# Routed rows in expert buckets: tiles of 128 slots, plain writes of the outputs

## The diff under test

Each batch's rows are written to DRAM as soon as it is routed: every expert has a bucket of 2048 rows, the place in it comes from two small products per batch, and GpSimd writes each row three times, once per choice, by indirect transfers. A row carries its values, its three places and its token. A tile has 128 slots; the first 12 tiles are the first 128 rows of each bucket, with the expert fixed in the program, and 47 more take expert and rows from tables that VectorE makes after the third tile. The destination of an output row, choice times 2048 plus token, is found on VectorE from what the row carries; the outputs are written plainly, and rows that hold no token are skipped by the bounds check. The last stage loads three arrays and adds them. The stores of rows by batch, the zeroing of the two arrays and the slot tables go. TensorE's output products are 15 of 256 columns per tile.

```diff
-HALF = 128
-SLOTS = 2 * HALF
-TILES = B * S * TOPK // SLOTS + E - 1
+SLOTS = 128
+CAP = B * S
+ROW = 2 * D + 8
+MORE = B * S * TOPK // SLOTS - 1
+TILES = E + MORE
+FAR = float(1 << 20)
...
-        def load_sums(eng, p):
...
+        def load_choice(eng, c):
+
+            eng.wait_ge(y_ready, TILES)
+            for i, s in enumerate(scattered):
+                eng.wait_ge(s, 16 * len(range(i, TILES, YS)))
             for q in range(4):
-                src = acc_dram[p][q * QB * S:(q + 1) * QB * S].rearrange("(b p) f -> p b f", p=S)
-                eng.dma_start(acc_s[p][:, q * QB:(q + 1) * QB, :], src).then_inc(acc_loaded[q], 16)
...
-                if has(b - 2):
-                    wait_alone(sp, hi2_ready, b - 1)
-                    wait_alone(sp, lo2_ready, b - 1)
-                    sp.dma_start(xn2_dram[bass.ds((b - 2) * S, S)], xn2hl[:]).then_inc(xn2_stored, 16)
...
-                if has(b, 0, B + 1):
-                    for a in acc_dram:
-                        sp.dma_start(a[bass.ds(b * HALF, HALF)], zeros).then_inc(zeros_stored, 16)
...
+            def dispatch(b, par):
+
+                wait_alone(pool, hi2_ready, b + 1)
+                wait_alone(pool, lo2_ready, b + 1)
+                wait_alone(pool, tok_ready, b + 1)
+                wait_alone(pool, pos_ready, 2 * b + 2)
+                for c in range(TOPK):
+                    g.indirect_dma_start(out=bucket_dram,
+                                         out_offset=bass.IndirectOffsetOnAxis(ap=pos_i[:, par, c:c + 1], axis=0),
+                                         in_=xpay[:, par, :].bitcast(I32), in_offset=None, bounds_check=E * CAP - 1,
+                                         oob_is_err=False).then_inc(dispatched[par], 16)
+
...
-            def gather(t, par):
-
-                wait_alone(pool, gathered[par], (t - par) * 16)
-                g.tensor_tensor(gidx[par][:], idx_tab[:, bass.ds(t * 2, 2)], zero_i[:], ALU.add).then_inc(gidx_ready, 1)
-                wait_alone(pool, gidx_ready, t + 1)
-
-                wait_alone(pool, xg_turned, t - 1)
-                for h in range(2):
-                    g.indirect_dma_start(out=xg[:, par, h].rearrange("p h f -> p (h f)"), out_offset=None,
-                                         in_=xn2_dram.rearrange("r h f -> r (h f)"),
-                                         in_offset=bass.IndirectOffsetOnAxis(ap=gidx[par][:, h:h + 1], axis=0),
-                                         bounds_check=B * S + HALF - 1, oob_is_err=False).then_inc(gathered[par], 16)
-
...
-            def scatter(t, par):
-
-                for h in range(2):
-                    wait_alone(pool, scattered[h], t * 16)
-                g.tensor_tensor(sidx[par][:], idx_tab[:, bass.ds(t * 2, 2)], zero_i[:], ALU.add).then_inc(sidx_ready, 1)
-                wait_alone(pool, sidx_ready, t + 1)
-                for h in range(2):
-                    wait_alone(pool, y_ready, 2 * t + h + 1)
-                    g.indirect_dma_start(out=acc_dram[h],
-                                         out_offset=bass.IndirectOffsetOnAxis(ap=sidx[par][:, h:h + 1], axis=0),
-                                         in_=y[:, par, h, :], in_offset=None, bounds_check=B * S + HALF - 1,
-                                         oob_is_err=False, compute_op=ALU.add).then_inc(scattered[h], 16)
...
+            def gather(t):
+
+                buf = t % XGS
+                if t >= XGS:
+                    pool.wait_ge(xg_turned, t - XGS + 1)
+                    pool.wait_ge(dest_ready, t - XGS + 1)
+                g.indirect_dma_start(out=xg_pay[:, buf, :].bitcast(I32), out_offset=None, in_=bucket_dram,
+                                     in_offset=bass.IndirectOffsetOnAxis(ap=idx_tab[:, t:t + 1], axis=0),
+                                     bounds_check=E * CAP - 1, oob_is_err=False).then_inc(gathered[buf], 16)
+
+            def scatter(t):
+
+                pool.wait_ge(dest_ready, t + 1)
+                pool.wait_ge(y_ready, t + 1)
+                g.indirect_dma_start(out=y_dram,
+                                     out_offset=bass.IndirectOffsetOnAxis(ap=dest[:, t % YS:t % YS + 1], axis=0),
+                                     in_=y[:, t % YS, :], in_offset=None, bounds_check=TOPK * B * S - 1,
+                                     oob_is_err=False).then_inc(scattered[t % YS], 16)
...
+            pool.wait_ge(xg_set, 1)
+            for s in dispatched:
+                pool.wait_ge(s, 48 * B // 2)
+            pool.wait_ge(table_made, made("idx_first"))
+            for t in range(XGS):
+                gather(t)
+            for t in range(TILES):
+                if t + XGS == E:
+                    pool.wait_ge(table_made, made("idx_more"))
+                if t + XGS < TILES:
+                    gather(t + XGS)
+                scatter(t)
 
...
+            def place(b, par, step):
+
+                if step == 0:
+                    dve.wait_ge(prefixed, b + 1)
+                    wait_some(dve, pos_ready, 2 * b)
+                    v.tensor_tensor(ohp[:], onehot[:, bass.ds(b, 1)].squeeze(1),
+                                    misc_b[:, D:D + E].unsqueeze(1).to_broadcast([128, TOPK, E]),
+                                    ALU.mult).then_inc(ohp_ready, 1)
+                else:
+                    wait_alone(dve, hi2_ready, b + 1)
+                    wait_alone(dve, ohp_ready, b + 1)
+                    v.tensor_reduce(xpay[:, par, D:D + TOPK], ohp[:], AX.X, ALU.add).then_inc(pos_ready, 1)
+                    wait_alone(dve, pos_ready, 2 * b + 1)
+                    v.tensor_scalar(pos_i[:, par, :], xpay[:, par, D:D + TOPK], 0.0, None, ALU.add).then_inc(pos_ready, 1)
 
...
-            step("prefix", v.scalar_tensor_tensor(prefix, base.unsqueeze(1).to_broadcast([128, B, E]), float(SLOTS),
-                                                  prefix_ps, ALU.mult, ALU.add))
-            after("prefix")
-            tt("oh_val", oh_val, onehot[:], prefix.unsqueeze(2).to_broadcast([128, B, TOPK, E]), ALU.mult)
...
-            step("pos_i", v.tensor_scalar(pos_i, pos, 0.0, None, ALU.add))
...
-                tt(f"at_tile_{h + 1}", at_tile[:, k], iota_s[:, 0:2 * TILES].unsqueeze(1).to_broadcast([128, CH // 2, 2 * TILES]),
-                   tile_of[:, k].unsqueeze(2).to_broadcast([128, CH // 2, 2 * TILES]), ALU.is_equal)
-            for h in range(2):
-                k = slice(h * CH // 2, (h + 1) * CH // 2)
-                tt(f"at_slot_{h + 1}", at_slot[:, k, :], iota_s.unsqueeze(1).to_broadcast([128, CH // 2, HALF]),
-                   slot_of[:, k].unsqueeze(2).to_broadcast([128, CH // 2, HALF]), ALU.is_equal)
...
+            tt("inval", inval_first, row_at[:], cnt_ps, ALU.is_ge)
+            after("inval")
+            step("own_first", v.scalar_tensor_tensor(own[:, 0:E], inval_first, FAR, row_at[:], ALU.mult, ALU.add))
+            step("idx_first", v.scalar_tensor_tensor(idx_tab[:, 0:E], inval_first, FAR, row_at[:], ALU.mult, ALU.add))
...
+            def tables():
+                dve.wait_ge(iotas_set, 2)
+                tt("more_cmp", more_cmp, cnt.unsqueeze(2).to_broadcast([128, E, 15]),
+                   step_at.unsqueeze(1).to_broadcast([128, E, 15]), ALU.is_gt)
+                after("more_cmp")
+                step("more", v.tensor_reduce(more, more_cmp, AX.X, ALU.add))
+                tt("tri", tri, iota_e[:].unsqueeze(2).to_broadcast([128, E, E]),
+                   iota_e[:].unsqueeze(1).to_broadcast([128, E, E]), ALU.is_ge)
+                after("tri")
+                tt("tri_more", tri, tri, more.unsqueeze(1).to_broadcast([128, E, E]), ALU.mult)
+                after("tri_more")
+                step("end", v.tensor_reduce(end, tri, AX.X, ALU.add))
...
+                step("idx_more", v.scalar_tensor_tensor(idx_tab[:, E:TILES], base_u, row_of[:], e_u, ALU.add, ALU.add))
...
+            def destination(t, n):
+
+                pay = xg_pay[:, n % XGS, D:D + TOPK + 1]
+                wait_alone(dve, gathered[n % XGS], (t - n % XGS) * (16 // XGS) + 16)
+                wait_some(dve, hit_summed, t)
+                v.scalar_tensor_tensor(hit[:], pay[:, 0:TOPK], own[:, bass.ds(t, 1)], choice_off[:],
+                                       ALU.is_equal, ALU.mult).then_inc(hit_ready, 1)
+                wait_alone(dve, hit_ready, t + 1)
+                wait_some(dve, dest_ready, t)
+                v.tensor_reduce(hit_sum[:], hit[:], AX.X, ALU.add).then_inc(hit_summed, 1)
+                wait_alone(dve, hit_summed, t + 1)
+                if not (isinstance(t, int) and t < YS):
+                    wait_alone(dve, scattered[n % YS], (t - n % YS) * (16 // YS))
+                v.tensor_scalar(dest[:, n % YS:n % YS + 1], hit_sum[:], pay[:, TOPK:TOPK + 1], FAR,
+                                ALU.add, ALU.add).then_inc(dest_ready, 1)
+
+            def output(t, n, par):
+
+                e = expert_of(dve, t)
+                if isinstance(t, int) and t < E:
```

(157 more changed lines are left out.)

300 lines of the change are left out of this document (133 added, 167 removed).

## What the kernel has to compute

```python
# x: (16, 128, 256) f32, ctx the same shape, klen: 16 integers
ln = layernorm(x)
qh = ln.reshape(16, 8, 16, 256)                # batch, head, head size, position
kh = vh = ctx.reshape(16, 8, 16, 256)
s = SCALE * log(klen)[:, None, None, None]
attn = softmax(s * einsum('bhdq,bhdk->bhqk', qh, kh), axis=-1)
x = x + einsum('bhqk,bhdk->bhdq', attn, vh).reshape(16, 128, 256)

h = layernorm(x)                               # 2048 tokens of 256
probs = softmax(h @ Wr + br)                   # 12 experts
top_vals, top_idx = top_k(probs, 3)
ew = softmax(top_vals)
out = 0
for e in range(12):
    sel = top_idx == e
    w_e = sum(where(sel, ew, 0)) / max(sel.sum(), 1)
    y = relu(h @ w1[e] + b1[e]) @ w2[e] + b2[e]      # 256 -> 640 -> 256
    out = out + sel.any(-1)[..., None] * (w_e * y)
phi = sigmoid(relu(out.mean(axis=1) @ Wp1 + bp1) @ Wp2 + bp2)
out = out * (1 - 0.8 * (phi > 0.7))
return x + out
```

## Baseline

| | |
|---|---|
| time, median of 3 runs | 628.02 us (626.77 to 628.55) |
| span of the profiled execution | 626.7 us |
| PE busy | 468.4 us (75%) |
| PEld (weight load) busy | 265.4 us (42%) |
| DVE (VectorE) busy | 385.2 us (61%) |
| ACT (ScalarE) busy | 282.9 us (45%) |
| POOL (GpSimd) busy | 325.2 us (52%) |
| chain that ended last | DMA 26%, issue 20%, DVE 18%, PE 14%, POOL 13% of the span |

### One profiled run, no edit

One profiled execution on the slowest core, in us unless ns is written; L12 is line 12 of the kernel. 1 busy time (PEld: TensorE's weight loads), 2 busy tenths in 40 slices (PEclk: granted clock), 3 DMA queues, 4 the chain that ended last, 5 costly groups with the idle time before them and its releaser, 6 DMA issues.

```text
span 626.7 us, 14199 instructions
## 1 busy us (share of the span) xinstructions
PE 468.4 (75%) x3820; PEld 265.4 (42%) x3821; DVE 385.2 (61%) x787; ACT 282.9 (45%) x562; POOL 325.2 (52%) x377
## 2 busy tenths in 40 slices
PE   0587888777789896028998888889888888888060
PEld 0122333333333333026766666566665566665020
DVE  4759898998999675985554444444444434444134
ACT  2277776767766453004444443344433444333001
POOL 4145444445553113456666766666667666664403
PEclk9999888999989899557999999999999999999675
DMA  6777776877884311302234333333333343333374
GB/s 203 219 217 191 211 228 191 227 204 215 228 229 127 112 60 51 111 18 77 43 60 67 59 59 59 60 65 60 58 63 62 59 67 57 60 62 41 54 248 134
DMA packets 75383, 72.32 MB, mean 115 GB/s; under 512 B 7519, under 2 KB 69915, under 8 KB 75227
## 3 DMA queue, kind: packets, MB, share of 16 engines
q1 hardware_dynamic: 58747, 50.47, 27.9%
q0 software_dynamic: 13440, 18.36, 18.1%
q10 hardware_dynamic: 3168, 3.15, 1.5%
HBM read 45.54 MB, written 26.35 MB: 115 GB/s over the span
## 4 chain that ended last, share of the span: by engine, by line
DMA 26%; issue 20%; DVE 18%; PE 14%; POOL 13%; SPq 4%; POOLq 2%; ACT 1%; DVEq 1%; ACTq 0%
DMA acc<-prob,sidx 19%; POOL prob L516 6%; PE bank L1051 5%; POOL acc L529 5%; DVE negm L718 3%; PE bank L1025 2%; DVE att L785 2%; PE bank L1036 2%; DMA qkop<-negmT 2%; DMA qkop<-acc 2%; DVE prob L841 2%; POOL sidx L525 1%; PE bank L1163 1%; SPq L334 1%; DVE mixed L706 1%
## 5 line engine op out<-in xcount | busy, mean ns | idle before, releaser
L662 ACT ACTIVATE hid<-bank,b1T 128x256 f32<-128x256 f32 x175 | 78.4, 468 | 158.9 <-PE bank L1163 156.1
L529 POOL DMA_INDIRECT acc<-prob,sidx x70 | 112.0, 1600 | 50.6 <-issue 40.6
L1163 PE MATMUL bank<-prob,w1s 128*128 128x256 f16 x1050 | 122.3, 275 | 10.3 <-issue 9.7
L954 DVE TENSOR_TENSOR mixed<-hid,wstage 128x768 f16<-128x768 f32 x70 | 58.0, 828 | 115.0 <-ACT wstage L670 115.0
L1179 PE MATMUL bank<-w2s,wstage 128*128 x350 | 115.8, 380 | 5.7 <-issue 3.9
L1163 PEld LDWEIGHTS bank<-prob,w1s 128*128 x1050 | 100.4, 98 | 28.2 <-issue 15.5
L516 POOL DMA_INDIRECT prob<-xn,gidx x70 | 77.0, 1100 | 47.3 <-issue 40.9
L718 DVE TENSOR_REDUCE negm<-bank 128x2 f16<-128x512 f32 x128 | 85.1, 676 | 24.1 <-PE bank L1025 22.2
L1181 PE MATMUL bank<-w2s,mixed 128*128 x350 | 95.4, 273 | 0.0
L590 ACT ACTIVATE prob<-bank 128x512 f32<-128x512 f32 x128 | 75.5, 590 | 35.3 <-PE bank L1036 34.2
L1025 PE MATMUL bank<-qkop 64*128 64x256 f16 x256 | 54.6, 299 | 28.3 <-DVE negm L718 13.8
(11 more groups left out here) (155 smaller groups left out, 582.0 us busy)
## 6 DMA issues: line engine op xcount, KB each, us to landing
wstage<-L_ffn_w SPq DMA_DIRECT2D x24, 640.0 KB, 4.8
qkop<-qk_parts SPq DMA_DIRECT2D x64, 128.0 KB, 4.1
acc<-hid SPq DMA_DIRECT2D x34, 128.0 KB, 3.4
qk_parts<-parts SPq DMA_DIRECT2D x16, 256.0 KB, 3.2
qk_parts<-parts SPq DMA_DIRECT2D x32, 128.0 KB, 2.7
ctx_k<-ctx SPq DMA_DIRECT2D x16, 128.0 KB, 2.9
ctx_v<-ctx SPq DMA_DIRECT2D x16, 128.0 KB, 2.8
xn<-xn2hl SPq DMA_DIRECT2D x16, 128.0 KB, 3.3
```

The lines of the kernel that those rows point to most:

```text
L529: g.indirect_dma_start(out=acc_dram[h], out_offset=bass.IndirectOffsetOnAxis(ap=sidx[par][:, h:h + 1], axis=0), in_=y[:, par, h, :], in_of ...
L662: a.activation(hid[:, c, :], bank[c][:, 0:SLOTS], ACT.Relu, bias=b1T[:, bass.ds(e, 1), c], scale=1.0 / WS).then_inc(hid_ready, 1)
L954: v.tensor_tensor(hid_lo[:, par, first_c:last_c, :], hid[:, first_c:last_c, :], hid_hi[:, par, first_c:last_c, :], ALU.subtract).then_inc( ...
L1163: mm = t.matmul(dst, w1s[:, bass.ds(e, 1), wp, k, c * 128:(c + 1) * 128].squeeze(1), xT[:, par, xp * KC + k, :], start=(i == 0), stop=(i = ...
```

## Expected

The prediction took GpSimd to pace the tile loop before, and TensorE and GpSimd about equally after, at 4.3 us a tile. It summed 628 - 44 - 18 + 5 + 6 + 7 = 584 us, range 563 to 612.

## On the chip

The edit cost 10.2% of the run time.

| | before | after |
|---|---|---|
| time, median | 628.28 us (626.77 to 630.06) | 693.25 us (689.53 to 694.43) |
| ratio, 95% interval | | 1.102 (1.098 to 1.107) |
| span of the profiled execution | 626.7 us | 691.4 us |
| PE busy | 468.4 us | 512.9 us |
| DVE busy | 385.2 us | 391.4 us |

A forecast was written before the change was run, and what follows sets the result against it.

The forecast's parts named there:

- The attention stage: Three bucket writes per batch, about 1.6 us each, enter GpSimd's queue ahead of the sum and normalisation: plus 6 us.
- The bytes that it set against each other: Attention stage: the bucket writes' 399 KB a batch replace 384 KB of stores and zeros.
- The tiles: Tile loop: 59 halved tiles at 4.3 us, 254 us, against 35 at 8.5 us, 298: minus 44 us.
- the term of the thirty products: Within a 128-slot tile's 4.3 us on TensorE: thirty products of 128 columns take 1.85 us.
- The strongest way to the other side: 128-column products cost nearly as much as 256-column ones: tile 5.6 us, loop 330, kernel about 660; slower given 0.05.
- The stretch between the stages: Slot comparisons and their products go, later tiles' tables move behind the first tiles: hidden products about 18 us sooner.
- The late tables: Tables of the 47 later tiles, made behind the first tiles, stall VectorE about 5 us: plus 5.
- The end: Three 2 MB arrays loaded, not two, 12.89 us becoming some 19, with a second addition: plus 7 us.

## Review

### Why the prediction was wrong

The main cause of the outcome is in two places. The change put three indirect writes per batch into GpSimd's in-order program, ahead of work that the attention stage waits for, and put the product of the places, which finds each row's place in its bucket, into a PSUM bank that the next transposes need: a batch took 16.3 us and not 12.1, and the last one was counted 64.1 us later. And it halved the products of the tiles without reducing what TensorE's queue does for each tile, which ate the gain of that stage. With the three writes moved behind the sum with x on GpSimd and the use of the places moved up on VectorE, the kernel took 647.1 us and not 693.3. With only the expert made a constant on TensorE in the 47 tiles that take it from a table, which leaves out the choice of their weights, it took 613.8; with all of this together, 565.8.

- **The attention stage, put at plus 6 us, cost 64.1.** This is the step that failed most. The prediction named the danger (the writes enter ahead of the sum and the normalisation), but priced it by a rough allowance. VectorE did wait for the sum (of x and the attention, on GpSimd), 10.0 us in all, but what held the batch up most was another operation behind the writes: the split of the next operands into halves, then SyncE's store of them, then the load of the maxima, for which TensorE stood still 25.2 us in all, 3.6 us in the batch that was followed. Moved behind the sum with x, where GpSimd had idled 3.8 us per batch in the kernel before, the same writes cost 31 us less. Their duration had been overestimated: about 1.0 us each, not 1.6; but GpSimd also waited for the places ahead of them, 20.4 us in all, which the prediction put at nothing. The bytes that it set against each other mix two units: 399 and 393 thousand per batch.
- **The bank.** The transposes of a batch's rows now wait until VectorE has used the product of the places in the same bank, 17.2 us in all; this was not in the prediction at all. With the use of the places moved up and the writes left in place, the kernel was 5 us faster, hardly more than its runs vary, and the wait for the maxima grew from 25.2 to 43.5 us; with the writes moved as well the same step was worth 15 us (662.5 to 647.1).
- **The tiles, put at minus 44 us, cost 9.5 more.** The step that failed is the term of the thirty products, 1.85 us. It was read from transposes, whose weight load has a fixed address. Tiles with a fixed expert needed just that: 1.84 us, and 1.68 us to the start of the next product. In the 47 tiles by table they took 2.7 us, about 89 ns each and not 56: twenty register instructions of 46 ns per tile, 0.92 us, compute the weights' addresses, and the products of 128 columns did not cover them. The tile took 5.5 us and not 4.3. With constant addresses the 59 tiles took 234.7 us, below the 254 forecast. That the run-time addresses cost the 81 us is shown by that run; that the twenty instructions are the larger part of it, and not the load of the expert's number, rests on their count and time.
- **The strongest way to the other side** was a product of 128 columns that costs nearly as much as one of 256, for its weight load. Its size for a tile was close (5.6 us), its mechanism was not: 30 pairs of load and product ran at 56 ns each wherever the address was fixed. The Trainium skill, page "TensorE: Matmul & The Clock Gate", section "Back-to-back issue gap", gives about 81 ns for a sustained stream of load and product at 128 columns, and 56 ns for the isolated gap; here the stream ran at 56 ns (1.68/30) with fixed addresses, and the measurement decides.
- **The stretch between the stages was right:** minus 18 was forecast, and from the last count of a batch to the first hidden products it went from 33.8 to 13.5 us. **The late tables** were put at 5 us, and TensorE's wait behind them was 5.29. **The end** was put at plus 7 and cost 11.5: the third array was queued behind the first, so the first sum started 16.5 us after the loads began and not 5.6.

The granted clock fell with the waits: 0.93 between the first and the last batch before, 0.74 after the change, 0.85 with the writes and the places moved; TensorE was busy 150.6, 189.8 and 165.0 us there, with 1387, 1421 and 1421 instructions. So part of the 64.1 us is nearly the same work at a lower clock; how much of it is the clock and how much the waits themselves was not separated. Nor was what makes the 18.0 us that stay after the moves, in which TensorE waits 16.6 us for VectorE's counts ahead of the product of the places.

### What to carry to other kernels

Before an operation is put into an in-order queue, look for everything behind it and follow each to the engine that waits in the end; the same three writes per batch cost 31 us less in time that GpSimd had idled than ahead of the split. When a product with a run-time address is made shorter, compare its new length with the register instructions between products: they were there before, with nothing to show for it in the products' pace. And of two waits in one lap, taking away only the lesser one showed almost nothing (5 us) and 15 us once the other was gone, so test them together before calling either harmless.

### What the runs showed of the hardware

- A register instruction in TensorE's queue took 46 ns. Twenty per tile stood among thirty products of 128 columns in the 47 tiles by table, which took 2.7 us, and none in the tiles with a constant expert, which took 1.84. About ten per tile among fifteen products of 256 columns changed their time from 1.67 to 1.69 us.
- GpSimd was busy 1.00 to 1.05 us on average for a plain indirect write of 128 rows of about 1 KB, and 1.6 us for an accumulating one; a gather took 1.07 to 1.12 us.
